# Gated delta-rule attention with a routed feed-forward: fewer idle products, a split closing product, earlier SiLU, another order of the last sums

## The diff under test

- The idle products go from 152 (304 passes) to 76: 26, 8, 14 in the lead-in become 14, 3, 5; 18, 5, 12, 35 of the first item become 8, 2, 5, 28; 5, 10, 4 of the last item become 2, 2; 5, 3, 4, 3 behind the last turn become 3, 2, 2.
- The closing products of the experts (`tail_out`) come in two parts, one ahead of `on_state` of the last item and one behind it.
- The SiLU of the feed-forward sum goes to a place one turn sooner on ACT, and a small SiLU of one column stands ahead of it, behind `S_hi`.
- Of the last sums, the heads but the last two are multiplied and added to x ahead of the last norm (`gate_heads`, `add_heads`); the last but one is multiplied and added by itself; the mean of squares of the last item's first chunk comes ahead of its second chunk's output.
- On POOL the inverse root of the norms of q and k of the first item stands a turn sooner in the list.

```diff
@@ lead-in, tensor
-        keep_busy(nc, S, 26)
+        keep_busy(nc, S, 14)
         pe.wait_ge(s_sw, 1)
         pe.wait_ge(s_xn, 1)
...
-        keep_busy(nc, S, 8)
+        keep_busy(nc, S, 3)
         pe.wait_ge(s_xl, 1)
...
-        keep_busy(nc, S, 14)
+        keep_busy(nc, S, 5)
@@ gpsimd
+            def first_unit(x):
+
+                if x.j == 0:
+                    unit(x)
+
+            def later_unit(x):
+
+                if x.j:
+                    unit(x)
...
-                at_lag(2, unit)
+                at_lag(2, later_unit)
...
                 at_lag(1, entering)
+                at_lag(1, first_unit)
                 at_lag(1, head_lo, 3)
@@ scalar
+            def silu_table(x):
+
+                if x.j == 2 * NE - 1:
+                    a.activation(one_silu[:], S["nw"][:], ACT.Silu)
...
                 at_lag(5, D_full, 1)
-                at_lag(5, tail_silu)
...
                 at_lag(4, S_hi)
+                at_lag(4, silu_table)
...
                 at_lag(5, but_last(y_hi))
+                at_lag(4, tail_silu)
                 at_lag(1, gelu, 1)
@@ vector
-            def branches(x):
-
-                ready(dve, s_acc, x.j)
-                dve.wait_ge(s_sg, 1)
-                v.tensor_tensor(acca[:], acca[:], accf[:], ALU.mult).then_inc(s_mul, 1)
+            def gate_heads(x):
+
+                if x.j == NJ - 2:
+                    ready(dve, s_acc, x.j - 1)
+                    dve.wait_ge(s_sg, 1)
+                    v.tensor_tensor(acca[:], acca[:], accf[:], ALU.mult).then_inc(s_mul, 1)
+
+            def add_heads():
+
                 dve.wait_ge(s_mul, 1)
                 v.tensor_tensor(xs[:, 0:NT], xs[:, 0:NT], acca[:], ALU.add).then_inc(s_mul, 1)
+
+            def gate_one_before(x):
+
+                ready(dve, s_out, x.j)
+                dve.wait_ge(s_mul, 2)
+                wide = lambda s: s[:].rearrange("p n h -> p (n h)")
+                v.tensor_tensor(wide(acca), prod[:], wide(accf), ALU.mult).then_inc(s_acc, 1)
+
+            def add_one_before(x):
+
+                ready(dve, s_acc, x.j)
+                v.tensor_tensor(xs[:, 0:NT], xs[:, 0:NT], acca[:], ALU.add).then_inc(s_mul, 1)
+
+            def first_norm(x):
+
+                if x.j == NJ - 1:
+                    last_y_norm(x, 0)
...
                 at_lag(5, but_last(y_lo))
+                at_lag(5, gate_heads)
                 at_lag(3, mask, 6, 0)
                 at_lag(2, matrix_A)
+                at_lag(4, first_norm)
                 at_lag(4, full_output_1)
...
             last_gated_1(final)
-            last_y_norm(final, 0)
+            add_heads()
             last_y_norm(final, 1)
-            add(one_before)
-            branches(one_before)
+            gate_one_before(one_before)
             last_y_lo(0)
+            add_one_before(one_before)
             last_y_lo(1)
             last_add(0)
             last_add(1)
@@ tensor
-                    for t in range(NT):
-                        mm(tail_to[:, t, :], gateT[:, t * P:(t + 1) * P], S["b2r"][:], start=True, stop=False)
-                        last = mm(tail_to[:, t, :], gateT[:, T + t * P:T + (t + 1) * P], biasr, start=False, stop=True)
-                    last.then_inc(s_to, 1)
+                    mm(tail_to[:, t, :], gateT[:, t * P:(t + 1) * P], S["b2r"][:], start=True, stop=False)
+                    mm(tail_to[:, t, :], gateT[:, T + t * P:T + (t + 1) * P], biasr, start=False, stop=True) \
+                        .then_inc(s_to, 1)
...
-                at_lag(4, busy, NJ - 1, 5)
+                at_lag(4, tail_out, 0)
                 at_lag(4, on_state)
+                at_lag(4, tail_out, 1)
+                at_lag(4, busy, NJ - 1, 2)
...
-                at_lag(4, tail_out)
-                at_lag(4, busy, NJ - 1, 10)
                 at_lag(4, solve, 1)
...
-                at_lag(1, busy, 0, 18)
+                at_lag(1, busy, 0, 8)
...
-                at_lag(2, busy, 0, 5)
+                at_lag(2, busy, 0, 2)
...
-                at_lag(4, busy, NJ - 1, 4)
+                at_lag(4, busy, NJ - 1, 2)
                 at_lag(4, outputs, 1)
...
-                at_lag(2, busy, 0, 12)
+                at_lag(2, busy, 0, 5)
...
-                at_lag(1, busy, 0, 35)
+                at_lag(1, busy, 0, 28)
                 at_lag(1, qk_to_tokens)
...
-            keep_busy(nc, S, 5)
+            keep_busy(nc, S, 3)
             last_y_T(final, 0)
-            keep_busy(nc, S, 3)
+            keep_busy(nc, S, 2)
             last_rows(final, 0)
-            keep_busy(nc, S, 4)
             last_y_T(final, 1)
-            keep_busy(nc, S, 3)
+            keep_busy(nc, S, 2)
             last_rows(final, 1)
```

More of the change, by code:

```diff
@@ L435, in main_phase @@
         yT = sb("yT", [P, 2, 4, P], F16)
+        one_silu = sb("norm_w_silu", [P, 1])
         def bank(name, shape, dt=F32):
@@ L1360, in last_add @@
                 dve.wait_ge(s_out, NJ + c)
-                dve.wait_ge(s_mul, 2)
+                dve.wait_ge(s_mul, 3)
                 v.tensor_tensor(acca[:, c], last_out[c], accf[:, c], ALU.mult).then_inc(s_acc, 1)
@@ L1556, in tail_add @@
                 if x.j == 2 * NE - 1:
-                    dve.wait_ge(s_to, 1)
+                    dve.wait_ge(s_to, NT)
                     dve.wait_ge(s_facc, 2 * NE)
@@ L1794, in tail_bias, with tail_out @@
                     last.then_inc(s_tB, 1)
-            def tail_out(x):
+            def tail_out(x, t):
                 if x.j == 2 * NE - 1:
[L1799 to L1802, removed]
-                    for t in range(NT):
-                        mm(tail_to[:, t, :], gateT[:, t * P:(t + 1) * P], S["b2r"][:], start=True, stop=False)
-                        last = mm(tail_to[:, t, :], gateT[:, T + t * P:T + (t + 1) * P], biasr, start=False, stop=True)
-                    last.then_inc(s_to, 1)
+                    if t == 0:
+                        take(x, "tail_out")
+                        pe.wait_ge(s_tc, 1)
+                        pe.wait_ge(s_tcb, 1)
+                        pe.wait_ge(S["s_c3"], 32)
+                    mm(tail_to[:, t, :], gateT[:, t * P:(t + 1) * P], S["b2r"][:], start=True, stop=False)
+                    mm(tail_to[:, t, :], gateT[:, T + t * P:T + (t + 1) * P], biasr, start=False, stop=True) \
+                        .then_inc(s_to, 1)
             def qk_to_tokens(x):
```

## The computation

```python
xn = _layernorm(x)                                    # x: (8, 256, 256)
# attention branch, 16 key heads, 32 value heads, head size 128
qkv = xn @ W_qkv.T;  z = xn @ W_z.T                   # then a causal convolution of 4 taps and SiLU
q, k = l2norm(q), l2norm(k);  beta = sigmoid(b_raw);  decay = exp(g)
def step(state, inp):                                 # over the 256 tokens
    state = state * d_t[..., None, None]
    Sk = einsum('bhi,bhij->bhj', k_t, state)
    delta = (v_t - Sk) * b_t[..., None]
    state = state + einsum('bhi,bhj->bhij', k_t, delta)
    return state, einsum('bhi,bhij->bhj', q_t, state)
y = o * silu(z);  y = y * rsqrt(mean(y * y) + 1e-6) * norm_w
s = einsum('btv,ov->bto', y, W_out)
# feed-forward branch, 8 experts of 1024 hidden channels, the first two of the router's softmax
for e in range(E):
    Ye = gelu(xn @ w1[e] + b1[e]) @ w2[e] + b2[e]
    Ce = gelu(b1[e]) @ w2[e] + b2[e]
    for k in range(TOP_K):
        mask = idx[..., k] == e
        out = out + any(mask) * wgt[..., k:k+1] * where(mask, Ye, Ce)
return x + s * silu(out)
```

## Where the time went without the edit

| | |
|---|---|
| time, median of 3 runs | 419.9 us (418.83 to 462.88) |
| the profiled execution: its time, its span | 419.06 us, 416.8 us (core 1, the slowest) |
| spans of the 8 cores | 413.1 to 416.8 us |
| busy share of the span | PE 94%, DVE 84%, ACT 81%, POOL 74% |
| granted TensorE clock, mean of a core | 0.990 to 0.996 |
| chain that ended last, by engine | PE 73%, ACT 10%, DVE 9%, issue 5%, POOL 2% |
| PE b_P<-ones (L88, the idle products) | x304 passes, 38.9 us busy, 287 ns mean |
| weights_raw<-in_wattn, 768.0 KB | issued at 1.74 us, landed 7.7 us after its issue |
| DVE x_tok, the last addition | starts at 414.23 us, 0.42 us |

### Its profile

One profiled execution on the slowest core, in us unless ns is written; L12 is line 12 of the kernel. 1 busy time (PEld: TensorE's weight loads), 2 busy tenths in 40 slices (PEclk: granted clock), 3 DMA queues, 4 the chain that ended last, 5 costly groups with the idle time before them and its releaser, 6 DMA issues.

```text
span 416.8 us, 12577 instructions; the slowest of 8 cores (413.1 to 416.8 us)
## 1 busy us (share of the span) xinstructions
PE 393.5 (94%) x4474; PEld 347.5 (83%) x4474; DVE 349.7 (84%) x937; ACT 339.1 (81%) x868; POOL 309.6 (74%) x337
## 2 busy tenths in 40 slices
PE   8998996998999999999999899999999999988795
PEld 8897885887888898989888788989888878876684
DVE  2697888697988999999999799999899889978434
ACT  1897586689898989898989789898989998975742
POOL 3846998658988898889897969889888856344102
PEclk9999998799999999999999999999999999999999
DMA  7659989566495949383949596574949000000000
GB/s 189 204 114 245 261 195 209 134 164 155 122 226 141 207 120 221 113 203 100 243 99 205 137 213 158 148 170 122 221 123 219 27 4 2 2 2 2 2 0 28
DMA packets 16445, 56.83 MB, mean 136 GB/s; under 512 B 1880, under 2 KB 6272, under 8 KB 12416
## 3 DMA queue, kind: packets, MB, share of 16 engines
q1 hardware_dynamic: 10304, 40.82, 33.8%
q0 software_dynamic: 6080, 15.21, 22.1%
HBM read 70.93 MB, written 0.29 MB: 171 GB/s over the span
## 4 chain that ended last, share of the span: by engine, by line
PE 73%; ACT 10%; DVE 9%; issue 5%; POOL 2%; DVEq 0%; ACTq 0%; POOLq 0%
PE b_shared L1655 8%; PE b_shared L1693 8%; PE b_shared L1679 7%; PE b_X L1873 6%; PE b_shared L1667 5%; PE b_shared L1962 4%; PE b_P L88 4%; PE b_shared L1925 4%; PE b_P L1861 3%; DVE conv L1190 3%; PE b_shared L1846 3%; PE b_s L1907 2%; PE b_s L1941 2%; PE b_shared L1814 2%; PE b_s L1933 2%
## 5 line engine op out<-in xcount | busy, mean ns | idle before, releaser
L1190 DVE SCALAR_TENSOR_TENSOR conv<-b_shared,conv_w,conv 128x255 f32<-128x255 f32 (+2 forms) x192 | 83.0, 475 | 5.9 <-ACT conv L912 5.5
L76 POOL TENSOR_TENSOR expert_lo<-weights_raw,expert_hi 128x512 f16<-128x512 f32 x64 | 73.7, 1156 | 0.3
L963 ACT CAST X_XT<-b_X 128x256 f16<-128x256 f32 x160 | 60.3, 384 | 8.6 <-PE b_X L1873 7.6
L76 POOL TENSOR_TENSOR front_w_lo<-weights_raw,front_w_hi 128x512 f16<-128x512 f32 x48 | 60.1, 1270 | 7.0 <-ACT front_w_hi L82 6.8
L1269 DVE TENSOR_TENSOR neg_P<-b_P,level_masks 128x128 f16<-128x128 f32 x160 | 45.4, 284 | 19.1 <-PE b_P L1861 18.6
L1861 PE MATMUL b_P<-X_XT,A_hi 128*128 128x64 f16 x384 | 43.6, 195 | 3.9 <-ACT X_XT L963 2.6
L1873 PE MATMUL b_X<-neg_P,X_XT 128*128 128x64 f16 x320 | 38.9, 193 | 4.4 <-DVE neg_P L1269 2.3
L88 PE MATMUL b_P<-ones 128*128 128x128 f32 x304 | 38.9, 287 | 1.1 <-POOL eps L184 1.1
L1873 PE MATMUL b_X<-X_XT,neg_P 128*128 128x64 f16 x320 | 38.6, 193 | 0.5 <-issue 0.5
L88 PEld LDWEIGHTS b_P<-ones 128*128 128x128 f32 x304 | 37.2, 202 | 1.6 <-POOL eps L184 1.1
L810 POOL TENSOR_TENSOR E_strict_beta<-E_incl_beta,identity_beta 128x512 f32<-128x512 f32 x16 | 20.3, 1268 | 24.4 <-DVE E_incl_beta L1224 24.4
(11 more groups left out here) (300 smaller groups left out, 1448.5 us busy)
## 6 DMA issues: line engine op xcount, KB each, us to landing
weights_raw<-in_wexp SPq DMA_DIRECT2D x16, 1024.0 KB, 9.8
weights_raw<-in_wattn SPq DMA_DIRECT2D x15, 1024.0 KB, 7.6
expert_hi<-in_wexp POOLq DMA_DIRECT2D x15, 512.0 KB, 10.4
front_w_hi<-in_wattn POOLq DMA_DIRECT2D x14, 384.0 KB, 10.4
decay_rows<-decay_scratch SPq DMA_DIRECT2D x16, 256.0 KB, 11.5
out_w_hi<-in_wattn POOLq DMA_DIRECT2D x7, 256.0 KB, 12.8
x_other<-in_x SPq DMA_DIRECT2D x7, 256.0 KB, 11.1
weights_raw<-in_wattn SPq DMA_DIRECT2D x1, 768.0 KB, 7.7
```

Of the source, the lines that this page charges most:

```text
L76: return g.tensor_tensor(lo, raw, hi, ALU.subtract)
L963: a.copy(grown(XX[x.q], ch, k), grown(b_X, ch, k)).then_inc(s_X[ch], 1)
L1190: ins = v.scalar_tensor_tensor(cv[:, m, old:], src, tap_weight(S, x.j, m, tap), cv[:, m, old:], ALU.mult, ALU.add)
```

## Timing with the edit

Run time stayed within half a per cent, down by 0.41%.

The changed kernel took 417.38 us (median of 14 runs, 416.59 to 419.39), the kernel before 419.67 us beside it: a ratio of 0.9959, 95% interval 0.9944 to 0.9974. By the ratio the change is worth 1.7 us (1.1 to 2.3), a quarter of the 6.8 us forecast. The profiled execution took 419.39 us, the longest of the 14; its cores span 409.1 to 417.5 us, and their mean granted clock went from 0.990 to 0.996 down to 0.971 to 0.987.

A forecast was written before the change was run, and what follows sets the result against it. Between about 60 and 390 us TensorE's true products were taken as the bound. Lead-in 2 us plus closing stretch 4.8 us gave 6.8 us off about 419.8: 413.0 us, range 409.5 to 417.5.

The forecast's parts named there:

- The lead-in, forecast 2.0 us: Kernel start to about 50 us: earlier transposes, 1 us plus 0.8 us, with fewer passes at 49 us counted 2 us in all.
- from 34 us on GpSimd works without a gap: Lead-in, about 34 to 50 us: GpSimd is continuously busy, so the earlier start passes through; part of the 2 us.
- between 60 and 390 us the change touches nothing: Middle of the kernel: bound by TensorE's true products, which the change leaves alone; no gain counted there.
- the right limit: First 10 us: ScalarE's high halves need a weight transfer landing near 9.4 us, so 1 us counted instead of over 2.
- The closing stretch, forecast 4.8 us: From about 390 us to the end: fewer idle products and reordered work save 2.5, 1.3 and 1 us.
- The freed places: Closing stretch: experts' half product ahead of the state, table load off ScalarE's way, last transposes without 8 idle passes; 4.8 us.
- the three pieces of the term (2.5, 1.3 and 1 us): Closing stretch: solve freed of 20 idle passes; SiLU, table load and sums moved, net; last transposes freed of 8 passes.
- The strongest way to slower: Lead-in: TensorE's clock falls to its lower level, some 10 us back, 423 us; slower by over 2% given 0.04.
- The 56 passes that it counts: Lead-in: idle passes left ahead of the first transposes, said to take double if the clock falls.

## Looking back

### Why the prediction was wrong: the direction held, two terms of the sum did not

The kernel took 417.38 us, a ratio of 0.9959 to the kernel before, which is a gain of 1.7 us. The forecast was a gain of 6.8 us, to 413.0 us, so 5.1 us are missing. Of the forecast, 2.0 us were to come from the lead-in and 4.8 us from the closing stretch. The main cause of the gap is TensorE's granted clock. With half of the idle products gone, it fell to half at places where it had stood at 1.00, and at two of them this cost time. At one of the two another part of the change, an operation moved forward in GpSimd's list, made the wait in which it fell. The sum of the forecast took the clock as 1.00 throughout.

**The lead-in, forecast 2.0 us: came and was lost again.** ScalarE's SiLU of z is a point that every core passes once for each item; in medians of the cores, that of the first item starts 1.1 us sooner (37.9 to 36.8 us), that of the third 0.9 us later (79.3 to 80.2 us). The step that failed was the reading that from 34 us on GpSimd works without a gap, so that the shift passes through. That was true of the list before. The change puts the inverse root of the first item's norms ahead of a 1.15 us piece of weight splitting, and its input is not yet there: GpSimd stands for 0.63 us. The prediction did not price this move at all. On core 1, the slowest, the strict decays, which the first item's matrix waits for, then start at 48.65 us: 48.76 before the change, 47.99 with the same few products and the root at its old place. TensorE waits 2.07 instead of 0.94 us ahead of the first level products. In 46 to 52 us it is busy for 3.4 us (3.3 to 3.4 us over the cores; 5.9 us on that core before the change, 3.9 to 4.2 us with the root at its old place), and then the clock is at half for 3.4 us on 6 cores of 8: the twelve projection products in a row behind that wait take 2.3 us (1.3 before the change).

With the root alone put back the kernel took 415.16 us, ratio 0.9886 (0.9865 to 0.9907), no core fell there, and the third SiLU came at 76.5 us. That is 2.2 us of the missing 5.1, by the medians of the runs (3.1 us by the ratios). With the root put back and the lead-in's idle products too it took 417.47 us. So with the root at its old place the cut in the lead-in is worth 2.3 us. In the kernel as changed, putting those products back cost nothing (416.71 us).

**That 2.3 us is near the forecast 2.0 us is in part luck.** The prediction said that between 60 and 390 us the change touches nothing. But in 66 to 78 us the clock had fallen on all 8 cores before the change (granted 0.72 or 0.86), and how long it stayed at half changed with the lead-in. From the second to the third SiLU of z the cores of all eight kernels took 19.9 to 20.4 us where they kept 1.00, and 21.2 to 23.8 us where they did not. With the root put back, 1.2 us of its 2.8 us at the third SiLU was there at the second, by the products that no longer held true work; the other 1.6 us came in this stretch, where only five cores fell.

**What set the first 10 us.** The forecast had the right limit and not its size: the transposes start 2.3 us sooner, but on the slowest core ScalarE's high halves start at 10.03 instead of 10.23 us, since the first weights land at 10.0 us. The 7.7 us from issue to landing had put this at 9.4 us, and 1 us was counted; 0.2 us came there, and 0.6 us in the median of the cores.

**The closing stretch, forecast 4.8 us: 2.0 us came.** From the rounded right side of the last but one item to the end, the median core took 30.2 us before and 28.2 us after. The freed places are as the forecast had them: half of the experts' product fills the wait ahead of the state, the table load fills a wait of ScalarE, the last transposes no longer stand behind eight idle passes. The step that failed is that the clock was taken as 1.00, and it falls in this stretch on all 8 cores. Over 392 to 404 us it averages 0.59 to 0.86, and on the slowest core the second half of the experts' product takes 2.0 us where the first took 1.1. The core that spent 3.4 us of the stretch at half clock (its last microsecond, in which TensorE is done, left out) needed 26.5 us for it, the five that spent 6.8 us needed 27.8 to 28.3, and the two that spent 10.2 us needed 29.2 and 29.3. Carried on to none at half clock that is some 25 us, an estimate, and 5 us below the 30.2 of before. So the term of 4.8 us was about right for full clock, and the falls took 3 us of it. That closing stretch at full clock was not run, and neither were the three pieces of the term (2.5, 1.3 and 1 us) apart, so what each of them gave is open.

**The products were not idle there either.** With the closing idle products put back the kernel took 419.02 us. The clock held on three cores and fell once on five, but the solve stood behind 20 passes again. Their cut is a gain of 1.6 us with the falls in it. On the kernel before, with no other part of the change, the fewer products made the closing stretch 1.1 us longer (31.3 against 30.2 us): there the waits were left empty. With all 152 products kept, the split, the SiLU and the sums gave 0.9 us. Together, fewer products and new order give 2.0 us, though the two apart come to a loss of 0.2 us.

**The strongest way to slower named the right thing in the wrong place.** It had the clock fall in the lead-in and cost some 10 us, and gave it a small chance. (The 56 passes that it counts stand ahead of the transposes of q and k; ahead of the first transposes, those of x, 28 are left.) The clock did fall in the lead-in: over 10 to 20 us seven cores average 0.83 to 0.97. It cost next to nothing: the first item's decays were ready at 25.5 us instead of 26.1. TensorE was not what the other engines waited for there. The falls that cost were near 50 us and in the last 25 us, where they do wait for it.

The Trainium skill ("TensorE: Matmul & The Clock Gate", section "What's actually happening") says that TensorE's clock is gated to half by how busy the engine has been of late. The trace agrees: on the cores where the granted clock was 0.83 or 0.84 in 46 to 56 us, PE was busy for 3.3 to 3.4 us in 46 to 52 us, and with the root put back, where the clock stayed at 1.00, for 3.9 to 4.2 us. It says too that the gate's phase is not tied to the kernel's start; that two cores of eight with the same program and the same waits, and PE busy for 3.3 us, kept 1.00 agrees with it.

### What to carry to other kernels

An idle product in a wait has two prices, what stands behind it and what the clock does without it, and both must be read before it is cut: cut it where true work stands behind it, and put true work in the place. Where few products are left, price each moved operation by when its input comes: one that is reached before its input stops its whole queue. Such a stall can cost more than its own length: 0.63 us of GpSimd made the second item's SiLU of z 0.4 us later on the cores that kept their clock and some 2 us on those that did not. A fall costs where the other engines wait for TensorE (near 50 us, at the end), and next to nothing where they do not (10 to 20 us).

### What the runs showed of the hardware

- Small changes ahead of a stretch change how long the clock is at half in it. Before the change all cores fell in 66 to 78 us (granted 0.72 or 0.86 to 0.87). In the changed kernel the six cores that fell near 50 us fell there again (0.74 to 0.86), and the two that had not stayed at 1.00. They passed the third SiLU at 76.0 us, 3.3 us ahead of the kernel before, though only 0.8 us of that was there at the second. That a fall near 50 us brings the later one is not shown: with the root put back no core fell near 50 us, and five fell in 66 to 78 us all the same.
- The cores do not agree. The changed kernel's spans run over 8.4 us (409.1 to 417.5), before over 3.7 us. The metric takes the slowest core, so a fall on some cores counts as one on all: the median core went from 56.4 to 57.1 us at the second SiLU, while the two undisturbed cores stood at 55.6.
- TensorE at times stops within a group of products, waiting for nothing that the profile shows. The chain that ended last of the kernel before, core 1, has one:

```profile
233.47 0.06 PE b_X L1873 x2
233.53 1.82 issue
235.34 0.22 PE b_X L1873 x2
```

In every kernel here nearly every core had one such stop of about 1.2 us in its middle, and some had two or three; their sum ranged from 0.8 to 4.1 us. The core with 4.1 us also had the longest middle, 286.3 us, against 281.3 us for the shortest. Their cause was not looked into.
